# Attention: the value products of a quad of heads as one block in the next quad's fourth unit

## The edit

In each quad, units 0, 1 and 2 no longer hold a piece of the value products; unit 3 holds all four, in the same order, after its own two score products. The four pieces that follow the last batch stay as they were.

```diff
                         if nxt:
                             sa_unit(b + 1, o, q, k)
                         st_unit(b, buf, q, k)
-                        if q == 0 and k < 4 and prev:
-                            pv(b - 1, o, 3, k)
-                        if q >= 1 and k < 4:
-                            pv(b, buf, q - 1, k)
+                        if k in (3,):
+                            for part in range(k - 3, k + 1):
+                                if q == 0 and prev:
+                                    pv(b - 1, o, 3, part)
+                                if q >= 1:
+                                    pv(b, buf, q - 1, part)
                         if q == 0 and k == 1 and before:
                             ranks(b - 2)
```

## What the kernel has to compute

```python
sim = jnp.einsum('bhid,bhjd->bhij', q, k) / math.sqrt(hd)
sim = jnp.where(causal_mask, neg, sim)
sim_max = jnp.max(sim, axis=-1, keepdims=True)
exp_sim = jnp.exp(sim - sim_max)
denom = jnp.sum(exp_sim, axis=-1, keepdims=True) + jnp.exp(denom_bias)
attn = exp_sim / denom
out = jnp.einsum('bhij,bhjd->bhid', attn, v)
```

## Where the time went without the edit

| | |
|---|---|
| time, median of 3 runs | 953.7 us (949.77 to 954.64) |
| the profiled execution | 950.01 us, span 948.2 us |
| TensorE busy | 750.4 us (79%) |
| VectorE busy | 585.9 us (62%) |
| ScalarE busy | 444.6 us (47%) |
| GpSimd busy | 364.9 us (38%) |
| value products, first to last start | 74.9 to 417.5 us |

### One profiled run, no edit

One profiled execution on the slowest core, in us unless ns is written; L12 is line 12 of the kernel. 1 busy time (PEld: TensorE's weight loads), 2 busy tenths in 40 slices (PEclk: granted clock), 3 DMA queues, 4 the chain that ended last, 5 costly groups with the idle time before them and its releaser, 6 DMA issues.

```text
span 948.2 us, 18285 instructions
## 1 busy us (share of the span) xinstructions
PE 750.4 (79%) x5366; PEld 460.2 (49%) x5367; DVE 585.9 (62%) x2086; ACT 444.6 (47%) x1091; POOL 364.9 (38%) x461
## 2 busy tenths in 40 slices
PE   3679999999999999861599999636767677787783
PEld 1234454545454545331599999613434223455462
DVE  6677787878787887446333333235564488878721
ACT  2016665656575666740466666413554301343431
POOL 6003333626363544654000000167775301245474
PEclk8559999999999999995799999856887888889897
DMA  3651434343444332013122222213324411111120
GB/s 98 126 119 50 92 73 89 99 84 104 81 103 84 90 88 62 19 43 95 54 64 66 65 62 66 72 56 95 105 68 133 170 56 45 52 60 54 43 67 28
DMA packets 77532, 73.05 MB, mean 77 GB/s; under 512 B 15556, under 2 KB 65480, under 8 KB 77288
## 3 DMA queue, kind: packets, MB, share of 16 engines
q1 hardware_dynamic: 65294, 55.73, 22.8%
q0 software_dynamic: 6656, 14.69, 5.1%
q10 hardware_dynamic: 5514, 1.79, 1.3%
HBM read 47.40 MB, written 24.77 MB: 76 GB/s over the span
## 4 chain that ended last, share of the span: by engine, by line
PE 51%; DVE 26%; POOL 8%; issue 6%; ACT 4%; DMA 4%; SPq 1%; ACTq 0%; POOLq 0%; DVEq 0%
PE bank L709 8%; PE bank L875 7%; PE bank L884 7%; PE bank L658 7%; DVE M L1703 4%; PE bank L682 4%; DVE arena L2068 4%; POOL arena L1531 4%; PE bank L1035 3%; PE bank L659 2%; DVE M L1704 2%; DVE M L1701 1%; DMA arena<-k_dram 1%; PE bank L718 1%; DVE M L1707 1%
## 5 line engine op out<-in xcount | busy, mean ns | idle before, releaser
L1186 ACT ACTIVATE arena<-bank 128x512 f32<-128x512 f32 x320 | 188.1, 599 | 126.0 <-PE bank L682 123.6
L658 PE MATMUL bank<-arena 96*128 96x384 bf16 (+3 forms) x512 | 145.0, 323 | 41.2 <-DMA arena<-k_dram 16.4
L1480 POOL TENSOR_SCALAR_AFFINE_SELECT arena<-arena 128x512 f32<-128x512 f32 (+1 forms) x160 | 83.5, 543 | 192.5 <-ACT arena L1186 192.1
L1531 POOL DMA_INDIRECT arena<-ys_dram,yrow x64 | 61.5, 961 | 177.0 <-DMA ys_dram<-arena 159.4
L1701 DVE TENSOR_REDUCE M<-bank 128x1 f32<-128x512 f32 x128 | 87.5, 688 | 61.6 <-PE bank L659 60.2
L682 PE MATMUL bank<-arena 128*128 128x384 bf16 (+3 forms) x512 | 122.3, 301 | 3.8 <-ACT arena L1186 3.4
L658 PEld LDWEIGHTS bank<-arena 96*128 96x128 bf16 x512 | 52.0, 101 | 129.2 <-issue 43.4
L1244 ACT ACTIVATE arena<-bank,arena 128x128 f32<-128x128 f32 x288 | 82.1, 367 | 48.5 <-PE bank L875 48.4
L659 PE MATMUL bank<-mask_a,identb 128*128 128x128 bf16 x512 | 102.8, 232 | 0.0
L709 PE MATMUL bank<-arena,Vaug 128*32 128x512 f32 (+3 forms) x1024 | 94.9, 444 | 0.0
L875 PE MATMUL bank<-arena 128*128 128x128 f32 x576 | 80.1, 283 | 0.1
(11 more groups left out here) (274 smaller groups left out, 1341.9 us busy)
## 6 DMA issues: line engine op xcount, KB each, us to landing
arena<-q_dram SPq DMA_DIRECT2D x96, 64.0 KB
arena<-k_dram SPq DMA_DIRECT2D x84, 64.0 KB
arena<-xs_dram SPq DMA_DIRECT2D x72, 64.0 KB, 1.7
ys_dram<-arena SPq DMA_DIRECT2D x72, 64.0 KB, 1.6
xn_dram<-arena SPq DMA_DIRECT2D x8, 512.0 KB, 3.4
q_dram<-arena SPq DMA_DIRECT2D x24, 128.0 KB, 1.7
k_dram<-arena SPq DMA_DIRECT2D x24, 128.0 KB, 1.8
arena<-key_dram SPq DMA_DIRECT2D x12, 256.0 KB, 3.6
```

What stands on the lines that cost most here:

```text
L658: mm(bk[:, cols:cols + w], QP[buf][0:MROW, h, t * P:(t + 1) * P], KP[buf][0:MROW, h, 0:w], start=True, stop=False)
L1186: A(PR[:, q % 2, k, :], bank[2 + u % 2][:], ACT.Exp, scale=SCALE).then_inc(exps_ready, 1)
L1480: last = g.affine_select(out=x, in_=x, compare_op=ALU.is_ge, fill=0.0, base=0, pattern=[[0, int(x.shape[1])], [1, P]], channel_multiplier=-1)
L1531: g.indirect_dma_start(Y[b % 3][i][:, t, :], None, ys_dram, bass.IndirectOffsetOnAxis(ap=yrow[:, b * T + t, i:i + 1], axis=0)).then_inc(ro ...
```

## Timing with the edit

About level: a run takes 0.34% less time than it did.

The changed kernel took 949.86 us (median of 20 runs, 945.14 to 952.75), the kernel before beside it 953.18 us (20 runs, 948.67 to 955.92): a ratio of 0.9966, 95% interval 0.9951 to 0.9981. That is 3.3 us less.

The account below looks back on a forecast made before the run. The prediction took TensorE as nearly full in attention batches (37.70 of 40 us), VectorE close behind. About 0.8 us saved a batch, 0.5 to 0.8 given back, made some 2 to 3 us less: 951 us, range 943 to 961.

Parts of the forecast that it names:

- some 2 to 3 us less: Whole kernel: the small net gain left after the saving in attention batches and what VectorE and ScalarE give back.
- The block should give back 0.4 us a quad, about 13 us: Value-product block: three changes between narrow products and scores fall away, four pieces taking about 2.3 instead of 2.7 us.
- would then run at about 0.75 us each: Units 1 to 3, two banks: score pairs wait for VectorE's 0.688 us maxima, from unit 9's maximum on.
- 0.4 to 0.5 us lost there, which cancels the gain: Quads 0 and 2, units 1 to 3: waits for maxima and small VectorE operations use up the block's saving.
- so 0.4 us remains: Quads 1 and 3: TensorE's projections or transposes among these units let each quad keep its 0.4 us saving.
- About 0.8 us less in a batch, 0.5 to 0.8 given back: Attention batch: about 0.8 us saved, of which VectorE and, in the last batch, ScalarE return 0.5 to 0.8.
- The way to the other side: Block in every quad: VectorE's and ScalarE's queues run dry, 0.3 us net lost in 31 quads, 963 us; slower: chance 0.24.

## Looking back

### Why the prediction was right in the sum and wrong in two of its terms

The forecast was 951 us, a range of 943 to 961 and "some 2 to 3 us less"; 949.86 us was measured, 3.3 us less. Main cause of the outcome: the block saves TensorE three turns each way between the narrow value products and the full-width products, 0.74 us in each of 31 quads, some 23 us in all; about six sevenths of this come back as waits. In a full batch 2.5 of 3.0 us come back, 2.1 us of it behind VectorE's maxima, which the value products in units 0 to 2 had hidden, and 0.3 us behind rows that VectorE normalizes. Putting three one-column full-width products between the pieces of the block added 0.73 to 0.76 us to every quad and took the kernel to 976.05 us. With the maxima cut to 128 columns the block saved 0.96 us a batch instead of 0.45 us, and with ScalarE's exponentials cut to 128 columns as well 2.31 us (1.4 us in two of four batches, where operations on VectorE took longer).

- "The block should give back 0.4 us a quad, about 13 us": the mechanism was right, the term was too small. It counted what the pieces lose when they stand apart (2.7 against 2.3 us), that is the three turns out of the value products, and took a pair of score products at 0.59 us with and without value products behind it. A pair that no value product follows takes 0.49 us, so the three turns into them save 0.30 us more. The measured term is 0.74 us a quad.
- That VectorE is already behind at unit 0, so that units 1 to 3 "would then run at about 0.75 us each": this was right for the last of them. In quad 0 of the changed kernel units 1, 2 and 3 started 1.00, 0.92 and 0.75 us after the unit in front, the first two later because unit 9's and unit 0's maxima stood behind small VectorE operations.
- "0.4 to 0.5 us lost there, which cancels the gain", for quads 0 and 2: too small as well. Against 0.74 us of saved turns quad 0 came out 0.42 us slower and quad 2 0.14 us faster, so 1.16 and 0.60 us were lost.
- That TensorE still has projections or transposes in quads 1 and 3, "so 0.4 us remains" in each: right in kind for quad 1, which kept 0.82 us. It failed for quad 3, which became 0.09 us slower. The transpose behind its unit 0 now starts 0.27 us late, 0.06 us after VectorE has normalized its rows, and units 2 and 3 start 0.79 and 0.60 us after the unit in front, behind maxima, where 0.49 us would do; the pieces no longer stand in front of these waits.
- "About 0.8 us less in a batch, 0.5 to 0.8 given back", for a total of 2 to 3 us: measured are 0.45 us less in a batch. That the sum came out near is in part luck: the saving (0.4 for 0.74 us a quad) and the loss were both taken too small.
- The way to the other side, VectorE's and ScalarE's queues that run dry in the block so that the next units start late, for a net loss of 0.3 us in every quad, did not come. Behind the block of quad 0, units 5, 6 and 7 start 0.56, 0.80 and 0.79 us after the unit in front, as they did before. Quad 0 alone lost as much net (0.42 us), and it lost it in front of the block; quad 1's saving outweighed it. With the block in quad 1 alone and the pieces apart in the other quads a batch took 45.58 us, 0.83 less than before, and the kernel 947.77 us (ratio 0.9942, 0.9908 to 0.9975).

### What to carry to other kernels

Count the turns between narrow and full-width products as work of their own, and measure both directions: the pieces that stand apart show only one of them, the neighbours' lengths the other. Before work of the busiest engine is gathered into a block, ask of each place that it leaves what ended just behind it there; an engine that a few tenths of a us of TensorE's work had hidden took most of the saving back here, and behind it stood others. Gather only where other TensorE work fills the place, as in quad 1 here, and judge by the length of one repeated part in the trace: the totals of the kernel before and of the changed one spread over some 7 us each, their quads in the middle of the stage repeated to 0.03 us. Where a trace lacks a product, the wait in front of the next one is shown too long and can be set down to the wrong engine: look at what ended just before it started.

### What the runs showed of the hardware

A one-column full-width product between two narrow pieces costs 0.25 us: 0.11 us until the next narrow product starts, and, by the difference of the blocks (3.03 and 2.29 us), 0.14 us by which the piece in front takes longer to the next start. Two products of 32 columns among full-width ones took 0.03 us each. The cost was the same in all four quads (0.73 to 0.76 us for three) and for the bf16 score products, whose pairs shorten from 0.59 to 0.49 us where no narrow product follows. It does not hang on the type: a full-width f32 product starts 0.21 us after a score product of 512 columns, a narrow one 0.31 us. The Trainium skill, on the page "TensorEngine Tiling (Array Packing)", section "Tiling Modes", says that switching the tiling mode, not merely the tile, drains TensorE. The trace agrees: within the block, where the mode stays, 16 narrow products follow each other in 2.36 us with no such gap, and each switch put between them costs 0.25 us. What in the engine takes this time the runs do not show.

Some operations on VectorE took several times as long in places where GpSimd ran operations on whole tiles beside them. In the changed kernel the negation of the maxima (128 x 32 elements) took 0.17 us in the middle quads 0, with GpSimd idle, and 0.42 to 0.43 us in the middle quads 2, beside GpSimd's subtraction and clearing; with the maxima short it took up to 2.00 us there. Normalizing two tiles of 128 x 128 took 0.60 us in one kernel and 2.80 us in another, beside five of GpSimd's clearings. It was not so everywhere (once the negation took 0.17 us beside a clearing), and no run took GpSimd's work away, so that GpSimd is the cause is not shown.

The granted clock was 1.00, the 2.4 GHz level, from 220 to 260 us before and after, so the waits that the block brought did not lower it.
